# Softmax rows of a fused attention and feed-forward kernel: row-sum scaling moved from ScalarE to VectorE, the high part no longer split, and the low part issued one row later

**Profiler page.** The page is one execution under the profiler, slowest core; times in us unless marked ns, Lnnn a source line. Parts: engine busy times, 40 slices in busy tenths (PEclk is TensorE's granted clock), DMA queues, the critical chain, the costliest instruction groups (busy, mean ns, idle before and its releaser), DMA issues.

```text
span 3130.2 us, 79769 instructions
## 1 busy us (share of the span) xinstructions
PE 2972.5 (95%) x24952; PEld 2580.2 (82%) x24952; DVE 2653.0 (85%) x7690; ACT 1876.1 (60%) x4314; POOL 1753.6 (56%) x2083
## 2 busy tenths in 40 slices
PE   7999999954999999999999999999999999999997
PEld 3868676853888888888888888888888888888886
DVE  6989888656888888888888888899999999999995
ACT  5343435212667666666766676676667666666763
POOL 2323232125666666666666666676677667767663
PEclk9999999966999999999999999999999999999999
DMA  1111111151111111111111111122221211122121
GB/s 39 55 55 55 55 55 48 51 204 50 49 50 48 50 54 50 49 54 47 49 50 53 50 49 55 49 57 57 63 59 55 60 56 56 56 62 61 54 60 43
DMA packets 273326, 177.65 MB, mean 57 GB/s; under 512 B 95758, under 2 KB 271090, under 8 KB 272754
## 3 DMA queue, kind: packets, MB, share of 16 engines
q1 hardware_dynamic: 273138, 175.50, 19.2%
HBM read 104.08 MB, written 54.54 MB: 51 GB/s over the span
## 4 chain that ended last, share of the span: by engine, by line
PE 74%; POOL 1%; issue 1%; DVE 0%; ACT 0%; DMA 0%; POOLq 0%; SPq 0%; DVEq 0%; ACTq 0%
PE b_ps L834 17%; PE b_ps L909 15%; PE b_ps L920 10%; PE b_ps L862 8%; PE b_ps L850 7%; PE b_ps L888 6%; PE b_ps L875 6%; PE b_ps L819 2%; PE b_ps L812 2%; PE b_ps L801 1%; POOL b_sq L1155 0%; POOL b_rn L1188 0%; POOL b_t L1177 0%; POOL b_kr L1193 0%; DVE b_probs L1103 0%
## 5 line engine op out<-in xcount | busy, mean ns | idle before, releaser
L967 ACT ACTIVATE b_probs<-b_probs,b_negmax 128x256 f32<-128x256 f32 x1024 | 505.9, 496 | 78.3 <-DVE b_negmax L1103 77.4
L834 PE MATMUL b_ps<-b_wqkv,b_hT_hi 128*128 128x512 f32 x1536 | 494.6, 403 | 1.0 <-DVE b_hT_lo L991 1.0
L909 PE MATMUL b_ps<-b_h2T,b_w 128*128 128x256 f16 x4224 | 474.1, 273 | 6.4 <-DMA b_h2T<-b_xh_hl 6.4
L909 PEld LDWEIGHTS b_ps<-b_h2T,b_w 128*128 128x128 f16 x4224 | 414.3, 98 | 55.2 <-DMA b_h2T<-b_xh_hl 6.8
L1155 POOL TENSOR_TENSOR b_sq<-b_sq 128x512 f32<-128x512 f32 (+5 forms) x768 | 418.9, 545 | 64.8 <-ACT b_sq L948 24.7
L1188 POOL TENSOR_TENSOR b_rn<-b_ss_min,b_mhalf 128x16 f32<-128x16 f32 x128 | 377.4, 2949 | 109.9 <-DVE b_ss_min L1015 109.7
L1116 DVE TENSOR_SCALAR b_probs<-b_probs,b_rinv 128x256 f32<-128x256 f32 x1024 | 409.6, 442 | 18.2
L1165 POOL TENSOR_TENSOR b_rstd<-b_var,b_mhalf 128x1 f32<-128x1 f32 x128 | 72.1, 564 | 552.0 <-DVE b_var L1076 552.0
L417 PE MATMUL a_ps<-a_xn_hl,a_E 128*128 128x256 f16 x3072 | 344.5, 273 | 8.8 <-DVE a_E L293 8.8
L920 PE MATMUL b_ps<-b_w,b_hid 128*128 128x256 f32 x1536 | 342.2, 379 | 1.2 <-DVE b_hid L1139 1.2
L417 PEld LDWEIGHTS a_ps<-a_xn_hl,a_E 128*128 128x128 f16 x3072 | 299.4, 98 | 44.2 <-ACT a_e L366 9.6
(11 more groups left out here) (138 smaller groups left out, 6221.7 us busy)
## 6 DMA issues: line engine op xcount, KB each, us to landing
b_hx<-xs_dram SPq DMA_DIRECT2D x256, 64.0 KB, 1.9
b_rot<-rot_dram SPq DMA_DIRECT2D x128, 128.0 KB, 2.1
b_xr<-xs_dram SPq DMA_DIRECT2D x128, 128.0 KB, 2.1
xp_dram<-b_xp SPq DMA_DIRECT2D x128, 128.0 KB, 1.7
b_h<-xp_dram SPq DMA_DIRECT2D x256, 64.0 KB, 1.8
a_x_res<-in_L_attn_x_dram SPq DMA_DIRECT2D x64, 128.0 KB, 2.2
x_dram<-a_x SPq DMA_DIRECT2D x64, 128.0 KB, 1.7
xs_dram<-a_xo SPq DMA_DIRECT2D x64, 128.0 KB, 1.8
```

The source lines that it names most:

```text
L834: last = nc.tensor.matmul(ps[:, bank, :], hT[:, k, :], wqkv[:, ds(layer(s), 1), part, k, bank * INNER:(bank + 1) * INNER], start=(k == 0 a ...
L909: last = nc.tensor.matmul(ps[:, bank, half * 2 * P:(half + 1) * 2 * P], w1[:, ds(layer(2 * j), 1), wp, k, first:first + P], h2T[:, hp, k, ...
L967: nc.scalar.activation(probs[:, h, :], probs[:, h, :], ACT.Exp, bias=negmax[:, h:h + 1], scale=-1.0, accum_out=rowsum[:, h:h + 1]).then_in ...
```

**Timings so far.**

- time, median of 3: 3132.01 us (3127.56 to 3133.66)
- profiled execution: 3132.01 us, span 3130.2 us, mean granted TensorE clock 0.979
- busy over the span: PE 95%, PEld 82%, DVE 85%, ACT 60%, POOL 56%
- 190 to 264 us (rows of batch 1): of 74 us: PE 67.3, DVE 61.5, ACT 53.7 busy; granted clock 0.98
- 264 to 342 us (its products): of 78 us: PE 78.0, DVE 69.4, ACT 8.2 busy; granted clock 1.00

**Reference program.**

```python
x = x + layernorm(attn(layernorm(x)))            # x: (4, 2048, 256) f32; this is the part that the change touches
x = x + layernorm(ffn_stack(layernorm(x), ...))  # two layers of local attention and a gated feed-forward

def attn(x):
    scores = einsum('bid,bjd->bij', x, x)
    a = softmax(scores, axis=1)                  # normalised over i
    return einsum('bij,bjd->bid', a, x)
```

**Patch.** The product of the row sum with 1/XS_SCALE goes from ScalarE to VectorE (`row_sum`). VectorE's order per row, which was high(g), low(g), becomes row_sum(g), low(g-1), high(g). The share of ScalarE in the high part is dropped, so VectorE writes all 2048 columns in every row.

```diff
-                act.wait_ge(e_full, g + 1)
-                nc.scalar.activation(colsum_s[:, u:u + 1], colsum[:, u:u + 1], ACT.Copy, scale=1.0 / XS_SCALE).then_inc(sum_scaled, 1)
-            high_share(b * WPB + WPB - 1)          # and high_share(g - 1) ahead of the exponential of rows 11 to 15
...
+            def row_sum(g):
+                u = g % 2
+                dve.wait_ge(e_full, g + 1)
+                nc.vector.tensor_scalar(colsum_s[:, u:u + 1], colsum[:, u:u + 1], 1.0 / XS_SCALE, None, ALU.mult).then_inc(sum_scaled, 1)
...
             def high_part(g):
...
-                first = SHARED_COLUMNS if g % WPB >= SHARED_FROM else 0
-                nc.vector.tensor_scalar(E[:, g % WPB, 0, first:S], e32[:, u, first:S], inv_sum[:, u:u + 1], None, ALU.mult).then_inc(e_hi, 1)
+                nc.vector.tensor_scalar(E[:, g % WPB, 0, :], e32[:, u, :], inv_sum[:, u:u + 1], None, ALU.mult).then_inc(e_hi, 1)
...
-                for g in range(first, first + WPB):
+                row_sum(first)
+                high_part(first)
+                for g in range(first + 1, first + WPB):
+                    row_sum(g)
+                    low_part(g - 1)
                     high_part(g)
-                    low_part(g)
+                low_part(first + WPB - 1)
```

More of the change, by code:

```diff
@@ L50 @@
 NT = LAYERS * NW
-SHARED_FROM, SHARED_COLUMNS = 10, S // 4
 BLOCKS_PER_BATCH = WPB + 1
@@ L139, in phase_a @@
         trans_done, xnT_ready = sem("trans_done"), sem("xnT_ready")
-        scores_done, raw_kept, e_full, e_hi, e_hi_act, e_lo = (sem(n) for n in ("scores_done", "raw_kept", "e_full", "e_hi", "e_hi_act", "e_lo"))
+        scores_done, raw_kept, e_full, e_hi, e_lo = (sem(n) for n in ("scores_done", "raw_kept", "e_full", "e_hi", "e_lo"))
         sum_scaled, inv_ready = sem("sum_scaled"), sem("inv_ready")
@@ L227, in _ @@
                         low_part(n, x_ring[:, n % ring, :])
-        def shared_rows(g):
-            return g // WPB * (WPB - SHARED_FROM) + g % WPB - SHARED_FROM + 1
         @block.vector
@@ L290, in low_part @@
                 dve.wait_ge(e_hi, g + 1)
-                if g % WPB >= SHARED_FROM:
-                    dve.wait_ge(e_hi_act, shared_rows(g))
                 nc.vector.scalar_tensor_tensor(E[:, g % WPB, 1, :], e32[:, u, :], inv_sum[:, u:u + 1], E[:, g % WPB, 0, :],
@@ L343, in keep_transposed @@
                 nc.scalar.copy(xnT[:, :, :, (n % WPB) * P:(n % WPB + 1) * P], ps_tr[n % 2]).then_inc(xnT_ready, 1)
[L345 to L349, removed]
             for n in range(WPB):
@@ L362, in _ @@
                                        scores[:, (j + 1) * P:S].rearrange("p (w n) -> p w n", n=P)).then_inc(raw_kept, 1)
-                    if j > SHARED_FROM:
-                        high_share(g - 1)
                     wait(act, e_lo, g - 1)
                     nc.scalar.activation(e32[:, u, :], scores, ACT.Exp, bias=negn[:, b % 2, j:j + 1], accum_out=colsum[:, u:u + 1]).then_inc(e_full, 1)
-                    act.wait_ge(e_full, g + 1)
-                    nc.scalar.activation(colsum_s[:, u:u + 1], colsum[:, u:u + 1], ACT.Copy, scale=1.0 / XS_SCALE).then_inc(sum_scaled, 1)
-                high_share(b * WPB + WPB - 1)
                 if b < B - 1:
```

**Outcome.** Run time went up by 1.5%.

The changed kernel takes 3178.79 us (median of 4, 3177.80 to 3181.57), the kernel before, in the same comparison, 3132.16 us. The ratio is 1.0152, with a 95% interval of 1.0138 to 1.0167: 46.6 us slower by the medians, some 48 us by the ratio.

What follows compares the result with a forecast made beforehand. The prediction took a loop of exponential and low part to set the score rows from row 2 on. Its terms, 4 x 11.2 + 3 x 0.9 = 47.5 us over 3132 us, gave 3180 us, range 3170 to 3190 us.

Steps and rivals of the forecast that it cites:

- The loop's length: Score rows: exponential and low part alternate, one turn taking 2.09 + 0.1 + 2.35 + about 0.05 us, given as 4.57 us.
- The forecast for a batch's rows: Exponentials of rows 0 to 15 of a batch: 68.9 us against 58.3, so 10.6 us more per batch.
- Which rows it sets: Score rows: gaps 1 and 2 stay at 4.81 and 4.65 us by TensorE; the other 13 become 4.57 us.
- The later start of the products: End of a batch's rows: products begin beside the last exponential, not 0.65 us ahead of it; 0.6 us more.
- The step on the next batch's preparation: Between batches: the last low part ends later and delays the next batch's preparation, some 0.9 us in three batches.

**Why the prediction was right on the main cause, and what its sum missed.**

The change costs 46.6 us, and 3180 us had been forecast for the measured 3178.8 us. The main cause is the order of VectorE's work. The low part of row g-1 now stands behind the row sum of row g, which waits for exponential g, while exponential g+1 waits for that low part because of the two buffers. So exponential and low part, which had overlapped, alternate at 4.54 us per row. With only the row sum moved behind the low part again, the kernel took 3149.0 us, 29 us less by the ratios (1.0152 against 1.0058). The kernel before with only this order took 3201.1 us against 3128.9 us.

- **The loop's length was right.** It was put at 4.57 us, from two stretches read off the kernel before (2.09 us from the start of an exponential to the scaling of its sum, 2.35 us for a low part) and two estimates (0.1 us for the row sum, 0.05 us of handover); these four add up to 4.59 us. The trace shows 4.54 us: 2.10, 2.34, 0.07 and 0.03. The forecast for a batch's rows, 10.6 us more, came out at 10.2 us, 40.8 us in the four batches.
- **Which rows it sets was right.** TensorE was said to set the gaps up to row 2 and the loop all later ones. The trace has 12 waits of the exponential for a low part per batch, from row 4 on. Row 3 shows no wait, since ScalarE was at a copy until then, but it too came 4.54 us after row 2, 0.03 us behind the end of the low part that it needs.
- **The later start of the products was right in size**, 0.6 us forecast and 0.70 us measured per batch.
- **The step on the next batch's preparation missed.** It was to cost 0.9 us in three batches by a late last low part, a figure for which no row was given. There was no such wait, since TensorE's products were late themselves. The wait showed up, at 0.73 us, only when TensorE's waits had been filled with repeated transposes, and then a later wait for GpSimd was 1.56 and not 2.28 us. From the first product of a batch to the next batch's first exponential that kernel took 97.15 us, where the kernel before took 96.96 us in the batch without a fall of the clock, so an estimate of what the late low part costs is 0.2 us.
- **TensorE's clock was left out of the sum.** The longer rows leave TensorE waiting for 4.1 to 4.9 us ahead of the products, where it was 2.2 us, and for up to 2.2 us ahead of a row's scores. In the changed kernel the clock was granted at 0.50 when they began, and in the first three batches the first 96 products took 13.13, 12.75 and 13.40 us; before, they took 10.64, 10.64 and 12.31 us. With TensorE's waits filled by repeated transposes they took 10.64 us each time and the kernel 3170.3 us. So the clock costs some 7 to 9 us of the changed kernel's time; a part of that, two dips of 1.7 us each, was there before. In the two traces the stretches behind the first products grew by 7.4 us in all.
- **The second phase was taken as unchanged**, and took 4.6 us less. Its code is the same, and it took 2405.1, 2400.5, 2404.8, 2399.6 and 2400.0 us in the profiled executions of the kernel before, the changed one, the one with the row sum behind the low part, the one with the order alone and the one with the repeated transposes. Between the kernel before and the changed one, the difference lies in the first 107 us and the last 76 us of the phase; the 2223 us between agree within 0.3 us. At both ends the granted clock is below 1.00 on average (0.81 and 0.82 over the first 100 us, 0.92 and 0.95 over the last 100). That the clock makes the difference fits these figures, but no run tests it.

That the sum fitted so closely is partly luck. Forecast were 42.4 us for the rows, 2.4 us for the later products and 2.7 us for the next batch's preparation, 47.5 us in all. The traces show 40.8 and 2.8 us for the first two, no wait for the third, and three terms that were not in the sum: 7.4 us in the stretches behind the first products, 0.6 us ahead of the first exponential, and 4.6 us less in the second phase, 47.0 us in all. The range, 20 us wide, had room for these errors.

How far the parts of the change differ: VectorE's own added work is the smaller part. With the loop opened, by the row sum of row g put behind the low part of row g-1, its step in the later rows was 3.97 us, where it was 3.51 to 3.52 us in rows 11 to 15 before. That left 20 us over the kernel before (3149.0 against 3128.9 us). In the traces, 7.3 us of it are rows and some 8 us the stretches from a batch's first product on, in whose first products the clock falls to half. But under the loop the same parts help: the kernel with the loop and without them took 22 us longer than the one with both (3201.1 and 3178.8 us), as ScalarE's scaling (0.20 us) and its share of the high part were then inside the loop (4.71 and 5.39 us per turn). So the loss doesn't split into fixed shares. With the added work put in first, that costs 20 us and the order then 29 us more. With the order put in first, that costs 72 us and the added work then takes back 22 to 24 us. Either way the order is the larger loss.

**What to carry to other kernels.**

Before reordering an in-order engine's work, follow each wait round: if an instruction that waits for the newest row is put ahead of the one that frees the oldest buffer, two buffers act as one, and the period is the sum of the durations around the loop (here 4.54 us) and no longer the time of the busier engine alone (3.52 us in the last rows before). Whatever else an engine issues inside the loop adds to it, as ScalarE's quarter of the high part did (5.39 us). Price it by adding up the durations around the loop and comparing with the present period; here that gave 4.57 us for the measured 4.54 us. Then look at what waits behind the longer period: a TensorE that is busy for less of the time ahead of a dense stretch can begin that stretch at half clock, as here (the first 96 products took 12.8 to 13.4 us in place of 10.64), and that is one more term.

**What the runs showed of the hardware that was not expected.**

- After TensorE's wait of 2.20 us ahead of the products, the clock was still 1.00 in three batches of the kernel before, and fell in the remaining one behind the same wait of 2.19 us (12.31 us for the first 96 products in place of 10.64). After waits of 3.8 to 6.0 us, with the thinly filled rows before them, it fell in every batch, at the latest in the first products (12.2 to 13.4 us for the first 96), and after 1.65 us, with the rows filled by repeated transposes too, in none. In the changed kernel the place of the fall varied. In batch 1 it fell during the scores of row 15. In batch 2 it fell in row 14, whose 14 transposes took 2.97 us and not 1.69 us, came back, and fell again in the long wait. In batches 0 and 3 it fell in the long wait. So the clock can fall among the thin rows, behind waits of 2.0 to 2.2 us, ahead of the longest wait; the runs don't part the two, as the repeated transposes filled both.
- A second place shows the same: after a wait of 2.28 us for GpSimd, with the transposes of the last tile between, the next batch's scores began at a lower clock in some batches only (a window of 0.83 and two of 1.00 in the kernel before, one of 0.87 and two of 1.00 in the changed one, 0.83 to 0.84 in all three of the kernel with the row sum behind the low part).
- A 128x1 row sum that was independent of the instruction after it cost VectorE 0.07 us ahead of the low part (262.44 to 262.51 in the changed kernel), while two dependent 128x1 instructions, the row sum and the reciprocal, start 0.18 us apart (234.55 to 234.73 with the row sum behind the low part). The Trainium skill's page "VectorE: DVE Perf Modes", section "The TRN2 errata — SBUF-src ops pay a fixed extra latency per instruction", has a fixed term for an instruction on SBUF data, about 150 cycles as measured, an estimate of 0.16 us at its 0.96 GHz; the 0.15 to 0.16 us of the one-column instructions here agree.
